# Moving the low halves of the up weights' second half into the next sequence's heads' stage

**Profile.** How to read it: one execution, slowest core, us unless ns; L and a number is a source line. 1 busy time by engine, 2 the same in 40 slices (tenths; PEclk the granted TensorE clock), 3 DMA queues, 4 the chain that set the end, 5 groups by cost and what they waited for, 6 DMA issues and landing times.

```text
span 1118.4 us, 27576 instructions
## 1 busy us (share of the span) xinstructions
PE 1075.0 (96%) x10435; PEld 912.2 (82%) x10435; DVE 959.6 (86%) x2543; ACT 778.9 (70%) x1772; POOL 277.7 (25%) x328
## 2 busy tenths in 40 slices
PE   4877999999999999999999999999999999999997
PEld 1664888888888888888888888888888888888897
DVE  8988798898988989898898989889898888988763
ACT  5873948668595876859677594867759587685653
POOL 2340314224031231404123140412403132140200
PEclk9995999999999999999999999999999999999999
DMA  7010000000000000000000000000000000000000
GB/s 210 7 39 10 2 11 7 1 16 1 11 7 11 6 2 16 1 11 6 6 11 2 11 7 11 6 1 16 2 11 6 11 7 6 6 6 1 7 2 10
DMA packets 18722, 14.60 MB, mean 13 GB/s; under 512 B 2408, under 2 KB 16160, under 8 KB 18592
## 3 DMA queue, kind: packets, MB, share of 16 engines
q1 hardware_dynamic: 17680, 12.76, 3.8%
q10 hardware_dynamic: 912, 0.09, 0.1%
HBM read 10.75 MB, written 2.10 MB: 11 GB/s over the span
## 4 chain that ended last, share of the span: by engine, by line
PE 89%; DVE 4%; issue 3%; ACT 2%; POOL 1%; SPq 0%; DMA 0%; POOLq 0%; DVEq 0%; ACTq 0%
PE O L565 19%; PE O L468 14%; PE S L484 5%; PE U L547 5%; PE U L548 5%; PE U L549 5%; PE J L382 5%; PE S L449 4%; PE J L343 4%; PE U L449 4%; PE S L404 4%; PE J L344 3%; PE J L345 3%; PE S L400 3%; PE O L475 2%
## 5 line engine op out<-in xcount | busy, mean ns | idle before, releaser
L777 ACT ACTIVATE hid<-U,b1c 128x256 f32<-128x256 f32 x512 | 200.5, 474 | 174.8 <-PE U L549 174.7
L565 PE MATMUL O<-w2s,hid 128*128 128x128 f32 x2048 | 251.1, 276 | 0.0
L565 PEld LDWEIGHTS O<-w2s,hid 128*128 128x128 f32 x2048 | 238.6, 192 | 2.9
L928 POOL TENSOR_SCALAR_AFFINE_SELECT P<-P 128x512 f32<-128x512 f32 x128 | 85.0, 664 | 618.6 <-ACT P L750 618.5
L468 PEld LDWEIGHTS O<-Vx,P 128*128 128x128 f32 x1536 | 188.0, 192 | 30.2 <-issue 14.3
L468 PE MATMUL O<-Vx,P 128*128 128x66 f32 x1536 | 188.6, 273 | 3.6 <-POOL P L928 2.0
L1198 DVE TENSOR_TENSOR_SCAN st<-aexp,u 128x256 f32<-128x256 f32 x256 | 178.8, 698 | 0.4 <-issue 0.3
L920 POOL TENSOR_TENSOR raw<-raw,nr 128x512 f32<-128x512 f32 x124 | 132.8, 1097 | 134.9 <-DVE nr L1066 134.9
L1208 DVE SCALAR_TENSOR_TENSOR y<-st,bc,y 128x256 f32<-128x256 f32 x240 | 133.5, 556 | 8.5
L547 PE MATMUL U<-h2h,w1h 128*128 128x256 f16 x480 | 130.9, 273 | 0.0
L549 PE MATMUL U<-h2h,w1l 128*128 128x256 f16 x480 | 130.9, 273 | 0.0
(11 more groups left out here) (204 smaller groups left out, 2048.0 us busy)
## 6 DMA issues: line engine op xcount, KB each, us to landing
xin<-in_L_attn_x SPq DMA_DIRECT2D x16, 128.0 KB, 2.1
xres<-in_L_attn_x SPq DMA_DIRECT2D x16, 128.0 KB, 2.3
hid<-in_L_ffn_w SPq DMA_DIRECT2D x2, 1024.0 KB, 6.5
out_dram<-fin SPq DMA_DIRECT2D x16, 128.0 KB, 1.8
raw<-in_L_ffn_Wq SPq DMA_DIRECT2D x1, 512.0 KB, 4.7
raw<-in_L_ffn_Wk SPq DMA_DIRECT2D x1, 512.0 KB, 6.4
raw<-in_L_ffn_Wv SPq DMA_DIRECT2D x1, 512.0 KB, 7.4
wos<-in_L_ffn_Wo SPq DMA_DIRECT2D x1, 512.0 KB, 11.4
```

The costliest lines, as they stand in the source:

```text
L565: last = mm(O[e % 2][:, t * P:(t + 1) * P], hid[:, e % 2, m, t * P:(t + 1) * P], w2s[:, e * FC + m, :], start=(m == 0), stop=(m == FC - 1))
L777: fn(hid[:, e % 2, f % FC, :], U[q % 2][:, m * SEQ:(m + 1) * SEQ], ACT.Gelu_apprx_tanh, bias=b1c[:, f:f + 1], scale=1.0 / WS).then_inc(gel ...
```

**Timings so far.**

- time, median of three (lowest to highest): 1125.51 us (1121.51 to 1126.7)
- the profiled execution: its time, its span: 1120.17 us, 1118.4 us
- TensorE matmul busy: 1075.0 us (96%)
- VectorE busy: 959.6 us (86%)
- ScalarE busy: 778.9 us (70%)
- chain that ended last: PE 89%, DVE 4%, issue 3%, ACT 2%

**Reference program.**

```python
# branch 1: a diagonal state space, 16 states (d) for each of 128 channels
xf = depthwise_conv(xn); dt = sigmoid(xf @ dt_w.T + dt_b) * (DT_MAX - DT_MIN) + DT_MIN
s = exp(dt * A) * s + (dt * x) * b          # a scan over the 256 positions
y = sum over d of s * c
# branch 2: attention with 16 heads, then 8 experts, all of them for every position
q, k = l2norm(h @ Wq) * q_scale, l2norm(h @ Wk) * k_scale;  v = h @ Wv
out = softmax(causal(10 * q k^T)) v @ Wo
h = layernorm(out);  gate = softmax(h @ gate_w + gate_b)
hid = gelu(h @ w1[e] + b1[e])               # the up weights: 8 experts x 128 x 512
moe = sum over e of gate[e] * (hid @ w2[e] + b2[e])
x + branch1 + layernorm(moe)
```

**Change tried.** VectorE made the low half of the second four experts in one operation of 2048 columns at step m = 3 of the first body's experts' stage. It now makes it in four operations of 512 columns, at steps k = 1 to 4 of the second body's heads' stage. TensorE's wait for it moves from the end of the first body to just ahead of the first expert in the second. Of sequence 0's 16 states, nine instead of ten are now done in the first body's heads' stage, and seven instead of six in its experts' stage.

```diff
--- before.py
+++ after.py
@@ -631,6 +631,8 @@
                     if new and k >= NP:
                         project_v(i + 1, 2 * (k - NP) + 1)
                     if old and k == 9:
+                        if not older:
+                            pe.wait_ge(w1_low, 2 * W1PARTS)
                         expert_up(i - 1, 0)
                 for m in range(NE + 2):
                     if new and m in TURN_AT:
@@ -664,8 +666,6 @@
                         turn(i + 2)
                     if new and m == 7:
                         step_sizes(i + 1)
-                    if not old and m == NE + 1:
-                        pe.wait_ge(w1_low, W1PARTS + 1)
 
             def tail():
                 for e in range(1, NE + 1):
@@ -1321,7 +1321,7 @@
             O_AT = {1: (5,), 3: (6, 7), 4: (8,), 5: (9, 10), 9: (12, 13)}
             O_LAST_AT = {2: (0, 1, 2), 3: (5,), 4: (6, 7, 8), 5: (9, 10), 7: (12, 13), 8: (14,), 9: (15,)}
             SCAN_AT = {1: (0,), 3: (1,), 5: (2,), 6: (3,), 8: (4,), 9: (5,)}
-            FIRST_SCAN_AT = {1: (0, 1), 2: (2,), 3: (3,), 4: (4,), 5: (5,), 6: (6,), 7: (7,), 8: (8,), 9: (9,)}
+            FIRST_SCAN_AT = {1: (0, 1), 2: (2,), 3: (3,), 4: (4,), 5: (5,), 6: (6,), 7: (7,), 9: (8,)}
 
             def body(i, older, old, new, newer):
                 for k in range(NP + 2):
@@ -1359,6 +1359,8 @@
                             add_state(i, d)
                     if not old and 2 <= k < 2 + W1PARTS:
                         split_w1(0, k - 2, W1PARTS)
+                    if old and not older and 1 <= k < 1 + W1PARTS:
+                        split_w1(1, k - 1, W1PARTS)
                 for m in range(NE + 2):
                     if old and m == 2:
                         o_step(i - 1, 15)
@@ -1376,9 +1378,9 @@
                     if old and 2 <= m <= NE:
                         scan(i, m + 7)
                         add_state(i, m + 7)
-                    if not old and 1 <= m <= 6:
-                        scan(i, m + 9)
-                        add_state(i, m + 9)
+                    if not old and 1 <= m <= 7:
+                        scan(i, m + 8)
+                        add_state(i, m + 8)
                     if old and m == 1:
                         o_step(i - 1, 14)
                     if new and m > 0 and m in TURN_AT:
@@ -1397,8 +1399,6 @@
                     if new and m == 6:
                         convolve(i + 1, 1)
                         convolve(i + 1, 2)
-                    if not old and m == 3:
-                        split_w1(1, 0, 1)
                     if newer and m == 7:
                         g_step(i + 2, 7)
                         g_step(i + 2, 8)
```

**After the run.** Run time stayed within half a per cent, down by 0.33%.

| | before | after |
|---|---|---|
| median of 20 executions | 1123.22 us | 1120.26 us |
| lowest to highest | 1120.16 to 1127.0 us | 1118.96 to 1121.54 us |
| the profiled execution: time, span | 1120.17 us, 1118.4 us | 1120.9 us, 1119.2 us |

The changed kernel takes 0.9967 of the time of the kernel before, with a 95% interval of 0.9957 to 0.9978, so it is faster by 2.5 to 4.8 us. The two profiled executions do not show it: the one of before is among the fastest of its 20, and the one of after among the slower half of its own. Stretches have to be compared one by one, not spans.

The account below looks back on a forecast made before the run. TensorE was taken to bound the kernel nearly everywhere, VectorE the first body's experts' stage. The terms 1.1 + 0.2 + 0.2 = 1.5 us came off 1125.5 us, giving 1124.0 us, range 1120.0 to 1127.5 us.

Parts of the forecast that it names:

- The split leaves VectorE's chain: First body's experts' stage: the 2048-column split leaves VectorE's chain to its last maximum, taking 2.20 us off it.
- The added state: Step 7, first body's experts' stage: a scan and an addition cost 1.1 us, 0.2 us of it filling VectorE's waits.
- the relieved heads' stage of the first body: VectorE is relieved of 1.1 us there, mostly turning into waiting; an earlier last division may bring 0.2 us.
- The four small splits: Second body's heads' stage: about 0.6 us each on VectorE, 2.4 us together, expected to be hidden, at cost 0.
- The way to a slower kernel: Second body: small splits hold up needed divisions and sums, putting 2.4 us plus 1 us knock-on on the path, 1127.4 us.
- The other fourteen bodies are untouched.: All bodies but the first two: no change in time, so the 1.5 us gain comes only once.
- the spread of the three runs before: Whole kernel: the forecast gain of 0.13% was said to lie inside the scatter of these runs.

**Why the prediction was too small: right on VectorE's chain, with no term for TensorE's clock.**

The measured gain is about 3 us: medians of 1123.22 and 1120.26 us, ratio 0.9967 with an interval of 0.9957 to 0.9978. The prediction had 1.5 us, all of it from VectorE's chain of work. The main cause is that VectorE, which sets the pace in the first body's experts' stage, no longer makes the 2048-column split there. With TensorE's clock held at full in both kernels, by small extra matmuls in its idle spots, that stage went from 30.16 to 28.59 us and the mean span from 1115.9 to 1114.1 us, 1.8 us. The rest is put down to how TensorE's clock happened to fall, by subtraction: the changed kernel's 20 executions have a mean of 1120.3 us, which leaves 1.3 us against the mean of all 87 executions of the kernel before (1123.4 us), and 1.9 us against the 20 that ran beside it (1124.0 us).

- **The split leaves VectorE's chain, 2.20 us.** Right. With only the split moved and the clock held up, the stage was 2.36 us shorter.
- **The added state gives 1.1 us back, of which 0.2 us falls into waits.** Right in kind; it cost 0.79 us at the steady clock and about 0.8 us when moved alone in the kernel without extra matmuls. Net, the stage gave 1.57 us (1.7 to 1.9 us in the traces without the extra matmuls), and the forecast 1.3 us.
- **0.2 us from the relieved heads' stage of the first body.** Wrong, but small. VectorE's wait for ScalarE at the end of that stage grew from 1.45 to 2.02 us, and TensorE gained nothing: from the first scores to the output matmuls it took 29.84 us in both kernels at the steady clock (42.27 to 72.11 us, and 42.00 to 71.84 us).
- **The four small splits cost nothing in the second body.** Right. Its heads' stage took 29.54 us before and 29.50 us after at the steady clock, although the first split took 1.12 us in the changed kernel's trace and not 0.6 us. The way to a slower kernel, in which they put 3.4 us on the path, did not come.
- **"The other fourteen bodies are untouched."** Off by 0.3 us. From the second body's output matmuls to the last body's scores it took 897.44 to 897.48 us in all six traces with the large split in place and 897.14 or 897.15 us in the four without it. It lies in one body, where one scan of VectorE took 1.04 us before and 0.68 us after and so held up a division that TensorE waited for; why that scan was slow is open.
- **The sum had no term for TensorE's clock, and the spread of the three runs before was taken as scatter.** This is the step that failed. The page before shows a slice at a granted clock of 0.5, and the sum leaves it the same after the change, without a reason. With that fall in the first experts' and second heads' stages, the kernel before took 61.5 to 62.9 us over both in three traces and 59.7 us with the clock held up: the falls cost 1.8 to 3.2 us. The changed kernel took 60.3 us in its one trace without extra matmuls, 2.2 us above its own 58.1 us with them. The last body may be the larger item: 31 of the 87 executions of the kernel before took over 1124.5 us, and the one of them that was traced lost 2.7 us to a fall in its last heads' stage; none of the 20 executions of the changed kernel took over 1121.54 us. As an estimate from these numbers, which assumes that all 31 had this fall and none of the 20 did, 31/87 of 2.7 us is 1.0 us on the mean, and 0.5 us comes from the first two stages (62.4 - 59.7 us against 60.3 - 58.1 us), together near the lower of the two remainders, 1.3 us, and short of the 1.9 us. No run shows this share directly.

The predicted time of 1124.0 us was counted down from 1125.51 us, the median of three executions, two of which are among the nine slowest of the 20 measured in the end; the median of those 20 is 1123.22 us. That hid part of the error in the size.

What stays open is whether, and why, the changed kernel is spared the fall in the last heads' stage. Its one trace has none there, but with extra matmuls everywhere except there its trace did fall (26.46 us in place of 25.23 us). In both kernels filled that way executions still came in two groups, about 3 us apart before and 1.5 us apart after. With only the split moved and no extra matmuls, a kernel that is 0.9 us faster than the changed one by the spans at a steady clock, four of eleven executions took 1123.85 to 1124.3 us, more than any of the changed kernel's 20. No trace shows where they lost it, but a small further change was enough to bring such times back. So this part of the measured gain may be luck of the timing.

**What to carry to other kernels.**

Where a stage has no matmuls to speak of and VectorE paces it, work that has no haste belongs in the next stage in which VectorE waits for TensorE: 2.4 us came off the one stage with the split alone moved, and four pieces of 512 columns cost nothing there. When one kernel's executions spread by more than the effect looked for, cut traces at fixed instructions and compare stretch by stretch; two whole spans here even had the wrong sign (1118.4 and 1119.2 us). A stretch at half clock belongs into the sum with what the change does to it, and filling TensorE's idle spots with matmuls whose result is not read is both a way to measure without it and, here, a gain of its own: the kernel before went from a median of 1122.89 to 1117.54 us by it alone.

**What the runs showed of the hardware.**

- Identical instructions after identical waits ran at either clock: four 128x128 transposes, made by matmuls, took 0.66 us in one execution and 1.12 us in another, both from 26.20 us on. One kernel's 87 executions spread over 1120.16 to 1127.0 us; with TensorE's idle spots filled by extra matmuls, six executions stayed within 1117.26 to 1118.05 us.
- The clock also fell late and with TensorE fairly busy, in one trace of the kernel before: at 1054 to 1058 us it fell with 3.44 of 4 us busy in that stretch, after 3.44 of 4 us in the one before. In the first two traces of the same kernel it did not fall there at all.
- Mean granted clock and time go together only loosely: 1122.2 us and 1125.3 us were both measured at 0.985. Where TensorE mostly waits for VectorE a fall cost little: the first experts' stage took 30.88 us at 0.50 from 82 us to its end, and 30.16 us with the clock held up. The next stage, where TensorE is the busy engine, took 31.77 us when it began at 0.50, and 29.54 us with the clock held up.
- In one execution of the kernel with only the split moved, the time nearly doubled (2148.84 us) while the granted clock was shown as 1.00. TensorE was busy for 2114.8 us in place of 1075.0 us, and a 128x128 fp32 matmul took 449 ns from its start to its end in place of 276 ns.
